# The causal mask of the diagonal score tiles: added by VectorE in PSUM instead of by a bf16 matmul with the identity

## The chip, the cores and the metric

The kernel runs on the 8 NeuronCores of one Trainium2 chip, each working on its own part of the tokens without talking to the others. The metric is the device time of the slowest core, in microseconds.

## The reference

Two transformer layers over 2048 tokens of width 256. Layer 0 has linear attention and a sparsified feed-forward. Layer 1, where the change lies, has causal softmax attention with 16 heads of 128 and a mixture of experts.

```python
def _L1_attn_ref(x, Wq, bq, Wk, bk, Wv, bv, Wo, bo):
    b, t, _ = x.shape                       # (2, 256) in the drawing, (1, 2048) in the call
    h, dh = (N_HEADS, D_HEAD)               # 16, 128
    scale = 1.0 / np.sqrt(dh).astype(np.float32)
    q = (x @ Wq + bq).reshape(b, h, t, dh)
    k = (x @ Wk + bk).reshape(b, t, h, dh).transpose(0, 2, 3, 1)
    v = (x @ Wv + bv).reshape(b, t, h, dh).transpose(0, 2, 1, 3)
    logits = jnp.einsum('bhtd,bhds->bhts', q, k) * scale
    mask = jnp.triu(jnp.full((t, t), -jnp.inf, dtype=x.dtype), k=1)
    weights = jax.nn.softmax(logits + mask, axis=-1)
    out = jnp.einsum('bhts,bhsd->bhtd', weights, v)
    out = out.transpose(0, 2, 1, 3).reshape(b, t, h * dh)
    return out @ Wo + bo
```

The query is reshaped straight to (head, token), so that 16 neighbouring query blocks of a token are tokens of one head, while the keys and values are laid out by head in the usual way.

## The kernel before

`layer0` computes the first layer on all cores alike, then the second norm, its transposes `xTh` and `xTl` (an fp32 value is kept as a high part and a low part in fp32r, and each product is made of the three matmuls of `PARTS`), and folds the key weights into the queries (`qkh`, `qkl`), so that scores are a product with the tokens themselves. `attention_and_outputs` is a second block of the program: it runs the attention loop, the value and output weights, the router and the experts.

The attention of a core consists of 32 row tiles of 128 rows, in two groups g of 16 (j = 0 to 15). Row tile j attends to the first j + 1 tiles of 128 tokens. They are joined into `steps`, 17 in all: step 0 has two tiles with j = 7; then for each group come seven pairs (j, 14 - j), each of 16 column tiles, which is 2048 columns and fills the four PSUM banks 0 to 3, and one step with j = 15 alone. In a pair the shorter tile stands first where j is 0 or 4, otherwise the longer one. `STEP_SECS` lists for each step the row tiles (sections) with their count u, j, g and the column tile at which each begins. `PIECES` cuts the sections at column 1024 (`PAIR`), the border between the two halves of a step.

The diagonal tile of a row tile is its last 128 columns. There the mask is added: 0 where the token may be seen, -1e30 elsewhere. It is the same [128, 128] matrix for every row tile, different on each core, and is loaded as `causal` by SyncE in layer 0. ScalarE casts it to bf16 (`czb`) and the identity too (`idb`, L787 and L788), and in `scores` TensorE closes each row tile with a matmul of the two that accumulates onto the scores (L1347). Each product of 512 columns or less has six matmuls (L1340), `tok, w` being what is read; the signal `s_ps` is raised once for each half of a step, after the second and the fourth bank.

Each engine has one queue, written out by hand.

- TensorE, for step i: `scores(i + 1, 0)` and `(i + 1, 1)`, which wait for the exponentials of the first half of step i (they read the same banks); `turn(i, 0)` and `(i, 1)`, transposes of the probabilities (L1361), into banks 4 and 5; `turn_out`, transposes of the outputs of step i - 1 (L1379); `scores(i + 1, 2)`; `turn(i, 2)` and `(i, 3)`, which wait for the low parts `pt_lo` of the transposes two before them; `scores(i + 1, 3)`; then `values(i, c)`, 48 matmuls of 256 columns (L1371). In step 0 the router's `logits` stand before the transposes, and `turn(0, 1)` waits until they are copied (`mx_set`).
- VectorE: the maxima over the first half of step i + 1 (`maximum`, L1658), the low parts `lo(i, 0)` and `lo(i, 1)` (L1688), the low parts of the outputs, sums and reciprocals, `lo(i, 2)` and `lo(i, 3)`, then the maxima over the second half and the biases `nb` (L1668, L1671). In step 0 the router's copy, maximum and subtraction (L1704, L1706, L1708) stand behind the first maxima. The order is written out from L1790 on.
- ScalarE: the high parts `hi` (L1528), the exponentials of step i + 1 (L1521), the scaled outputs (L1537).
- GpSimd: outside the loop's path, but at its start it adds the output bias to the residual (L1643), which waits for the loads of `bo1` and `tie`.

Bank (0, 1) of step 0, like (0, 0), is computed at the end of the layer-0 block by `first_scores`; the mask matmul for it is issued at the head of the second block. After the loop come the heads, the output weights, and 25 expert units (`up`, `down`), whose weights are loaded in turn into buffers that the loop frees.

Of the kernel before, what the change touches and what calls it, by code (L numbers as in the profile page):

```python
# [6 lines left out]
F32 = mybir.dt.float32  # L7
FR = mybir.dt.float32r
BF16 = mybir.dt.bfloat16
ALU = mybir.AluOpType  # L10
ACT = mybir.ActivationFunctionType
# [7 lines left out]
P = 128  # L19
T = 2048  # L20
D = 256
KT = D // P
# [38 lines left out]
PARTS = ((0, 0), (0, 1), (1, 0))  # L61
# [11 lines left out]
def addresses():  # L73
    at, a = {}, SBUF_START
    for name, kb in (("w0h", 32), ("w0l", 32), ("xTh", 16), ("xTl", 16), ("acc", 16), ("qkh", 32), ("qkl", 32), ("o32", 2), ("cst", 4),
                     ("stg", 12), ("resid", 2), ("ident", 0.5), ("xoh", 2), ("xol", 2), ("small", 0)):
        at[name] = a
        a += int(kb * 1024)

    a = at["qkh"]  # L80
    for name, kb in (("hsh", 8), ("hsl", 8), ("hh0", 8), ("hh1", 8), ("qp", 16), ("ab", 8), ("sg", 4), ("cnt", 4), ("win", 6)):
        at[name] = a
        a += kb * 1024
    at["xn"], at["ks"], at["mnk"], at["pr"] = at["hh1"], at["cnt"], at["win"], at["acc"]
    return at


AT = addresses()


def build(nc, d, ctab, out):

    with ExitStack() as top:
        def sem(name):
            return top.enter_context(nc.semaphore(name))

        m = {"ps": top.enter_context(nc.psum_tensor("ps", [P, 8, CH], F32))}
        m["wh"], m["wl"], m["xTh"], m["xTl"], m["acc"] = [nc.alloc_sbuf_tensor_at(n, s, t, offset=AT[n]) for n, s, t in (
            ("w0h", [P, W0_COLS], FR), ("w0l", [P, W0_COLS], FR), ("xTh", [P, KT, T], FR), ("xTl", [P, KT, T], FR), ("acc", [P, NT, D], F32))]
        m["qkh"], m["qkl"] = [nc.alloc_sbuf_tensor_at(n, [P, 2, KT, NT, P], FR, offset=AT[n]) for n in ("qkh", "qkl")]  # L100
        m["stg"], m["resid"], m["ident"] = [nc.alloc_sbuf_tensor_at(n, s, F32, offset=AT[n]) for n, s in (
            ("stg", [P, STAGES, STAGE]), ("resid", [P, OWN // P, D]), ("ident", [P, P]))]
        m["xoh"], m["xol"] = [nc.alloc_sbuf_tensor_at(n, [P, KT, OWN], FR, offset=AT[n]) for n in ("xoh", "xol")]
        m["czb"], m["idb"] = [nc.alloc_sbuf_tensor_at(n, [P, P], BF16, offset=AT["small"] + 2 * P * k) for k, n in enumerate(("czb", "idb"))]
        m["c_bf"] = sem("a_c_bf")
        m["causal"] = nc.alloc_sbuf_tensor_at("causal", [P, P], F32, offset=AT["o32"])
        layer0(nc, d, m, sem)
        attention_and_outputs(nc, d, m, ctab, out, sem)


def run_of(nc, at):

    def place(name, shape, dt):
        a = at[0]
        at[0] += -(-math.prod(shape[1:]) * (2 if dt == BF16 else 4) // 32) * 32
        assert at[0] <= SBUF_END
        return nc.alloc_sbuf_tensor_at(name, shape, dt, offset=a)

    return place


def half_of(h):

    return 1 - h // HG


def first_scores(nc, m):

    for c in range(2):
        n = 0  # L130
        for k in range(KT):
            for a, b in PARTS:
                qk, x = (m["qkh"], m["qkl"])[a], (m["xTh"], m["xTl"])[b]
                nc.tensor.matmul(m["ps"][:, c, :], qk[:, half_of(0), k, NT // 2 - 1, :], x[:, k, c * CH:(c + 1) * CH],
                                 start=n == 0, stop=n == KT * len(PARTS) - 1 and c == 0, skip_group_check=True)
                n += 1


def layer0(nc, d, m, sem):
# [6 lines left out]
    acc, resid, wh, wl, ident, ps, stg, xTh, xTl, qkh, qkl = [m[k] for k in (  # L146
        "acc", "resid", "wh", "wl", "ident", "ps", "stg", "xTh", "xTl", "qkh", "qkl")]
# [4 lines left out]
    small = run_of(nc, [AT["small"]])  # L152
# [69 lines left out]
    for n in range(1, NCH):  # L222
        u = n * NI0
# [40 lines left out]
    with nc.Block() as block:  # L264
# [336 lines left out]
        def _(act):  # L601
# [77 lines left out]
            def own_query(n):  # L679
                if n == 0:  # L680
                    act.wait_ge(c_in, 96)
                if n == 3:
                    act.wait_ge(qk_ps, HW)
                for p in range(QP):
                    act.wait_ge(lq_ps, n * QP + p + 1)
                    nc.scalar.activation(query_out(n, p), ps[:, pair("lq", n) + p, :], ACT.Identity, bias=bq[:, p:p + 1]).then_inc(lq_rdy, 1)

            def key_fold_hi(n):
                if n == 0:
                    act.wait_ge(hs_lo, NCH * NI0)  # L690
                if n == 2:
                    act.wait_ge(y_ps, downs(2 * NCH - 1))
                for h in range(n * HW, (n + 1) * HW):
                    act.wait_ge(qk_ps, h + 1)
                    nc.scalar.activation(key_out(qkh, h), keyed(h), ACT.Copy).then_inc(qk_hi, 1)
# [87 lines left out]
            key_fold_hi(1)  # L783
            second_input_hi(3)
            key_fold_hi(2)
            act.wait_ge(causal_in, 16)
            nc.scalar.activation(m["czb"][:], m["causal"][:], ACT.Copy).then_inc(m["c_bf"], 1)  # L787
            nc.scalar.activation(m["idb"][:], ident[:], ACT.Copy).then_inc(m["c_bf"], 1)  # L788
            own_query(3)
            key_fold_hi(3)  # L790

# [309 lines left out]
def attention_and_outputs(nc, d, m, ctab, out, sem):  # L1101
# [3 lines left out]
    xTh, xTl, wh, wl, qkh, qkl, xoh, xol, resid, ident, ps = [m[k] for k in (  # L1105
        "xTh", "xTl", "wh", "wl", "qkh", "qkl", "xoh", "xol", "resid", "ident", "ps")]
# [9 lines left out]
    STEP_SECS, count = [], 0  # L1116
    for step in steps:
        secs, at = [], 0
# [7 lines left out]
    PAIR = 2 * CH  # L1126
# [20 lines left out]
    CSLOTS = 4  # L1147
    small = run_of(nc, [AT["small"] + 4 * P])
    qp = nc.alloc_sbuf_tensor_at("pr", [P, KT, T], F32, offset=AT["pr"])
    czb, idb, c_bf = m["czb"], m["idb"], m["c_bf"]  # L1150
    mx = small("mx", [P, 2, 3], F32)
    nb = small("nb", [P, 2, 2], F32)
    rs = small("rs", [P, N, 3], F32)
# [1 line left out]
    o32, cst = [nc.alloc_sbuf_tensor_at(n, s, F32, offset=AT[n]) for n, s in (("o32", [P, 2, D]), ("cst", [P, CSLOTS, OWN]))]  # L1155
# [1 line left out]
    pth, ptl = [w[:, QW:QW + NT * P].rearrange("p (t x) -> p t x", t=NT) for w in (wh, wl)]  # L1157
    pr = [qp[:, k, :] for k in range(2)]
    xT, w, qk, pt = (xTh, xTl), (wh, wl), (qkh, qkl), (pth, ptl)
    (s_ps, mx_rdy, nb_rdy, ex_rdy, sum_rdy, ri_rdy, pT_ps, pt_hi, pt_lo, pv_ps, o_rdy, oT_ps, oT_hi, oT_lo) = [sem("t_" + s) for s in (  # L1160
        "s_ps mx_rdy nb_rdy ex_rdy sum_rdy ri_rdy pT_ps pt_hi pt_lo pv_ps o_rdy oT_ps oT_hi oT_lo").split()]

    estg = m["stg"]
    cT32 = small("cT32", [P, MT, P], F32)
# [89 lines left out]
    def flat(a, b):  # L1254
        return ps[:, 0:TC, :].rearrange("p a b -> p (a b)")[:, a:b]

    def exps(i, end):

        return cumx[i] + sum(a < end for _, a, _ in PIECES[i])
# [8 lines left out]
    def place(x, j, g):  # L1268
        return x[:, 1 - g, :, j, :]

    with nc.Block() as block:
# [53 lines left out]
        def _(pe):  # L1325
            def scores(i, c):
                if i:

                    pe.wait_ge(ex_rdy, exps(i - 1, (c // 2 + 1) * PAIR))
                for u, j, g, at in STEP_SECS[i]:  # L1330
                    a, b = max(at * P, c * CH), min((at + j + 1) * P, (c + 1) * CH)
                    if a >= b:
                        continue
                    tok, w = a - at * P, max(b - a, 2 * P)
                    ends = b == (at + j + 1) * P
                    n = 0
                    for k in range(KT):
                        for x, y in PARTS:
                            if (i, c) != (0, 1):
                                e = nc.tensor.matmul(flat(a, a + w), place(qk[x], j, g)[:, k, :], xT[y][:, k, tok:tok + w],  # L1340
                                                     start=n == 0, stop=n == 5 and not ends, skip_group_check=True)
                            n += 1
                    if ends:
                        if i == 0:
                            pe.wait_ge(c_bf, 2)

                        e = nc.tensor.matmul(flat(b - P, b), idb[:], czb[:], start=False, stop=True, skip_group_check=True)  # L1347
                if c % 2:
                    e.then_inc(s_ps, 1)

            def turn(i, c):
# [302 lines left out]
        def _(dve):  # L1654
            def maximum(i, x):
                k, a, b = PIECES[i][x]
                dve.wait_ge(s_ps, 2 * i + a // PAIR + 1)
                nc.vector.tensor_reduce(mx[:, i % 2, x:x + 1], flat(a, b), AX.X, ALU.max).then_inc(mx_rdy, 1)  # L1658

            def bias(i, q):  # L1660
# [35 lines left out]
            def maxima(i, q):  # L1696
                for x, (_, a, _) in enumerate(PIECES[i]):
                    if a // PAIR == q:
                        maximum(i, x)
# [86 lines left out]
            def hidden_lo(u):  # L1786
                dve.wait_ge(h_hi, u + 1)
                nc.vector.tensor_tensor(hl[:, u % HSLOTS, :], weighted(u), hh[:, u % HSLOTS, :].bitcast(F32), ALU.subtract).then_inc(h_lo, 1)

            maxima(0, 0)  # L1790
            bias(0, 0)
            maxima(0, 1)
# [140 lines left out]
```

## Time and profile before

| | |
|---|---|
| median of 2 runs | 609.99 us (598.81 to 621.17) |
| the profiled execution, its own time | 579.12 us |
| its span, slowest core (core 0) | 577.3 us |
| spans of the 8 cores | 567.0 to 577.3 us |
| mean granted TensorE clock | 0.994 to 0.999 |
| TensorE matmul busy | 553.5 us, 96% |
| VectorE busy | 337.3 us, 58% |
| ScalarE busy | 290.8 us, 50% |
| GpSimd busy | 107.3 us, 19% |

The attention loop takes the time from about 254 us to 492 us of the span; layer 0 lies before it, the heads and the experts behind it. In the rows below the columns of a timeline are start and duration in us, engine, line, operation, output and inputs with their shapes, how many instructions the row joins, and, in brackets, how long the engine was idle before it and what ended that. A matmul's duration contains the pipeline behind it, so that neighbours overlap: what an instruction takes of the engine is read from the distance between starts.

### The profile page before, as it was taken

How to read it: one execution, taken by the hardware profiler on the slowest of the kernel's cores; microseconds unless marked ns; L12 is line 12 of the kernel's file. 1: busy time of each engine (PE TensorE's matmuls, PEld its weight loads, DVE VectorE, ACT ScalarE, POOL GpSimd, SP SyncE). 2: the span in 40 equal slices, each digit the busy share in tenths (PEclk: the TensorE clock that was granted, in tenths of full speed). 3: DMA queues.
4: the chain of work that ended last, by engine and by line, in shares of the span. 5: the costliest groups of instructions: out<-in, count | busy, mean ns of one | idle time of the engine just before them, and what ended most of it. 6: DMA issues, size and time to landing. Idle time of an engine off the chain costs nothing.

```text
span 577.3 us, 9320 instructions; the slowest of 8 cores (567.0 to 577.3 us)
## 1 busy us (share of the span) xinstructions
PE 553.5 (96%) x3600; PEld 497.8 (86%) x3600; DVE 337.3 (58%) x668; ACT 290.8 (50%) x545; POOL 107.3 (19%) x65
## 2 busy tenths in 40 slices
PE   4789999999999999989999999999999999998996
PEld 3678878988888889778999999999999999998996
DVE  5755389978978884735444554454444443743443
ACT  2688743357247254654444444434444445864562
POOL 0128512010010000910110000000000000345782
PEclk9899999999999999999999999999999999998999
DMA  7802021000000000113011000000001002426870
GB/s 150 257 4 74 1 92 37 0 6 0 1 6 0 2 10 0 42 23 113 1 38 37 0 1 2 1 1 0 2 4 37 1 22 62 129 94 187 237 231 19
DMA packets 15422, 27.78 MB, mean 48 GB/s; under 512 B 2433, under 2 KB 9362, under 8 KB 15378
## 3 DMA queue, kind: packets, MB, share of 16 engines
q1 hardware_dynamic: 15378, 27.18, 16.8%
q8 instruction: 29, 0.48, 0.3%
q14 instruction: 15, 0.12, 0.1%
HBM read 26.63 MB, written 0.28 MB: 47 GB/s over the span
## 4 chain that ended last, share of the span: by engine, by line
PE 52%; DMA 1%; DVE 1%; ACT 0%; issue 0%; DVEq 0%; ACTq 0%
PE ps L1371 17%; PE ps L1340 16%; PE ps L1452 6%; PE ps L1361 5%; PE ps L1462 3%; PE ps L1416 2%; PE ps L1430 2%; DMA pr<-in_wexp 1%; PE ps L1379 1%; PE ps L1347 0%; ACT w0h L1555 0%; DVE w0l L1688 0%; DVE mx L1658 0%; DVE sc L1708 0%; ACT w0h L1528 0%
## 5 line engine op out<-in xcount | busy, mean ns | idle before, releaser
L1658 DVE TENSOR_REDUCE mx<-ps 128x1 f32<-128x1024 f32 (+7 forms) x48 | 42.5, 910 | 106.3 <-PE ps L1340 100.7
L1371 PE MATMUL ps<-w0h 128*128 128x256 f32 x272 | 78.2, 288 | 0.0
L1371 PE MATMUL ps<-w0h,w0l 128*128 128x256 f32 x272 | 76.9, 283 | 0.0
L1371 PE MATMUL ps<-w0l,w0h 128*128 128x256 f32 x272 | 76.9, 283 | 0.0
L1528 ACT ACTIVATE w0h<-ps 128x512 fp32r<-128x512 f32 x68 | 37.3, 595 | 61.0 <-PE ps L1361 60.8
L1651 POOL TENSOR_TENSOR w0l<-pr,w0h 128x768 fp32r<-128x768 f32 x14 | 26.7, 1913 | 205.3 <-ACT w0h L1555 205.3
L1521 ACT ACTIVATE pr<-ps,nb 128x1024 f32<-128x1024 f32 (+7 forms) x48 | 41.1, 863 | 39.6 <-DVE nb L1668 33.7
L1340 PE MATMUL ps<-xTh,qkh 128*128 128x512 f32 (+2 forms) x156 | 60.7, 389 | 0.0
L1340 PE MATMUL ps<-xTh,qkl 128*128 128x512 f32 (+2 forms) x156 | 56.8, 364 | 0.0
L1340 PE MATMUL ps<-xTl,qkh 128*128 128x512 f32 (+2 forms) x156 | 56.7, 363 | 0.0
L455 PE MATMUL ps<-xTh,w0h 128*128 128x512 f32 x128 | 52.3, 409 | 0.0
L1371 PEld LDWEIGHTS ps<-w0h 128*128 128x128 f32 x272 | 52.2, 192 | 0.0
L1371 PEld LDWEIGHTS ps<-w0l,w0h 128*128 128x128 f32 x272 | 52.1, 191 | 0.0
L1371 PEld LDWEIGHTS ps<-w0h,w0l 128*128 128x128 f32 x272 | 52.0, 191 | 0.0
L1688 DVE TENSOR_TENSOR w0l<-ps,w0h 128x512 fp32r<-128x512 f32 x68 | 43.8, 684 | 13.2 <-ACT w0h L1528 13.2
L455 PE MATMUL ps<-xTh,w0l 128*128 128x512 f32 x128 | 50.0, 391 | 0.0
L455 PE MATMUL ps<-xTl,w0h 128*128 128x512 f32 x128 | 49.9, 390 | 0.0
L1361 PE MATMUL ps<-ident,pr 128*128 128x128 f32 x272 | 35.9, 273 | 0.9 <-DVE w0l L1688 0.8
L1361 PEld LDWEIGHTS ps<-ident,pr 128*128 128x128 f32 x272 | 31.2, 140 | 5.1 <-issue 2.0
L641 ACT ACTIVATE sg<-ps 128x512 f32<-128x512 f32 x32 | 19.1, 595 | 29.1 <-PE ps L455 28.6
L1340 PEld LDWEIGHTS ps<-xTh,qkl 128*128 128x128 f32 x156 | 29.3, 188 | 4.6
L918 DVE TENSOR_TENSOR win<-ab 128x1536 bf16<-128x1536 f32 (+2 forms) x24 | 30.1, 1308 | 4.6 <-ACT ab L652 4.6
(235 smaller groups left out, 1332.7 us busy)
## 6 DMA issues: line engine op xcount, KB each, us to landing
pr<-in_wexp SPq DMA_DIRECT2D x14, 384.0 KB, 5.3
stg<-in_wexp SPq DMA_DIRECT2D x11, 384.0 KB, 5.4
stg<-in_w SPq DMA_DIRECT2D x6, 512.0 KB, 9.0
stg<-in_wk SPq DMA_DIRECT2D x4, 512.0 KB, 5.0
stg<-in_wv SPq DMA_DIRECT2D x4, 512.0 KB, 8.4
stg<-in_wo SPq DMA_DIRECT2D x4, 512.0 KB, 4.3
acc<-in_x SPq DMA_DIRECT2D x3, 512.0 KB, 12.8
cst<-ctab SPq DMA_DIRECT2D x8, 128.0 KB, 5.0
```

The source lines that it names most:

```text
L455: e = nc.tensor.matmul(ps[:, pair("gu", u) + g, :], w[a][:, o:o + P], x[b][:, k, cols(n)], start=c == 0, stop=c == 5)
L641: nc.scalar.activation(sg[:, i % 2, :], ps[:, pair("gu", u), :], ACT.Silu).then_inc(sg_rdy, 1)
L918: nc.vector.tensor_tensor(win[:, o:o + c, :], ab[:, a:a + 1, :].broadcast_to([P, c, CH]), ab[:, a + 1:4, :], ALU.is_ge).then_inc(win_rdy, 1)
L1340: e = nc.tensor.matmul(flat(a, a + w), place(qk[x], j, g)[:, k, :], xT[y][:, k, tok:tok + w], start=n == 0, stop=n == 5 and not ends, skip ...
L1361: e = nc.tensor.transpose(ps[:, turned(c), k * P:(k + 1) * P], pr[i % 2][:, t * P:(t + 1) * P], ident[:])
L1371: e = nc.tensor.matmul(ps[:, 6 + u % 2, 0:D], pt[a][:, t, :], w[b][:, token_tile(t - at):token_tile(t - at) + D], start=t == at and k == 0 ...
L1452: e = nc.tensor.matmul(ps[:, bank(u), z * OWN:(z + 1) * OWN], ring[a][u % RING][:, c + k * P:c + (k + 1) * P], xo[b][:, k, :], start=i == ...
L1521: nc.scalar.activation(pr[i % 2][:, a:b], flat(a, b), ACT.Exp, bias=nb[:, i % 2, k:k + 1], scale=SCALE, accum_out=rs[:, i, x:x + 1]).then_ ...
L1528: nc.scalar.activation(pth[:, c * TC:(c + 1) * TC, :], ps[:, turned(c), :].rearrange("p (t x) -> p t x", x=P), ACT.Copy).then_inc(pt_hi, 1)
L1651: nc.gpsimd.tensor_tensor(b, staged(2 * NW + u), a.bitcast(F32), ALU.subtract).then_inc(u_lo, 1)
L1658: nc.vector.tensor_reduce(mx[:, i % 2, x:x + 1], flat(a, b), AX.X, ALU.max).then_inc(mx_rdy, 1)
L1688: nc.vector.tensor_tensor(ptl[:, c * TC:(c + 1) * TC, :], ps[:, turned(c), :].rearrange("p (t x) -> p t x", x=P), pth[:, c * TC:(c + 1) * ...
```

## The change

The mask is no longer added by TensorE. `causal` stays in fp32 and is placed where `czb` and `idb` were; the two casts and the 32 matmuls are gone. VectorE adds `causal` to the last 128 columns of a row tile in PSUM ahead of the maximum over the piece that ends there, signals `cz_rdy`, and waits for that signal before the maximum. `s_ps` now comes from the last score matmul, and bank (0, 1) of step 0 has no signal in the second block any more; the maximum over the first half of step 0 waits for nothing but the load of the mask. The exponentials read the banks after the maxima, as before.

```diff
@@ build
-        m["czb"], m["idb"] = [nc.alloc_sbuf_tensor_at(n, [P, P], BF16, offset=AT["small"] + 2 * P * k) for k, n in enumerate(("czb", "idb"))]
-        m["c_bf"] = sem("a_c_bf")
-        m["causal"] = nc.alloc_sbuf_tensor_at("causal", [P, P], F32, offset=AT["o32"])
+        m["causal"] = nc.alloc_sbuf_tensor_at("causal", [P, P], F32, offset=AT["small"])
@@ first_scores
-                                 start=n == 0, stop=n == KT * len(PARTS) - 1 and c == 0, skip_group_check=True)
+                                 start=n == 0, stop=n == KT * len(PARTS) - 1, skip_group_check=True)
@@ layer0, ScalarE
             key_fold_hi(2)
-            act.wait_ge(causal_in, 16)
-            nc.scalar.activation(m["czb"][:], m["causal"][:], ACT.Copy).then_inc(m["c_bf"], 1)
-            nc.scalar.activation(m["idb"][:], ident[:], ACT.Copy).then_inc(m["c_bf"], 1)
             own_query(3)
@@ attention_and_outputs, TensorE, scores
-                    ends = b == (at + j + 1) * P
                     n = 0
                     for k in range(KT):
                         for x, y in PARTS:
                             if (i, c) != (0, 1):
                                 e = nc.tensor.matmul(flat(a, a + w), place(qk[x], j, g)[:, k, :], xT[y][:, k, tok:tok + w],
-                                                     start=n == 0, stop=n == 5 and not ends, skip_group_check=True)
+                                                     start=n == 0, stop=n == 5, skip_group_check=True)
                             n += 1
-                    if ends:
-                        if i == 0:
-                            pe.wait_ge(c_bf, 2)
-
-                        e = nc.tensor.matmul(flat(b - P, b), idb[:], czb[:], start=False, stop=True, skip_group_check=True)
-                if c % 2:
+                if c % 2 and (i, c) != (0, 1):
                     e.then_inc(s_ps, 1)
@@ VectorE
             def maximum(i, x):
                 k, a, b = PIECES[i][x]
-                dve.wait_ge(s_ps, 2 * i + a // PAIR + 1)
+                if i or a >= PAIR:
+                    dve.wait_ge(s_ps, 2 * i + a // PAIR)
+                u, j, g, at = STEP_SECS[i][k]
+                if b == (at + j + 1) * P:
+                    nc.vector.tensor_tensor(flat(b - P, b), flat(b - P, b), causal[:], ALU.add).then_inc(cz_rdy, 1)
+                    dve.wait_ge(cz_rdy, u + 1)
                 nc.vector.tensor_reduce(mx[:, i % 2, x:x + 1], flat(a, b), AX.X, ALU.max).then_inc(mx_rdy, 1)
@@
+            dve.wait_ge(causal_in, 16)
             maxima(0, 0)
```

## Rows read from the trace of the kernel before

**Rows 1.** The page: TensorE's busy time, the chain by engine, an issue group.
```profile
PE 553.5 (96%) x3600; PEld 497.8 (86%) x3600; DVE 337.3 (58%) x668; ACT 290.8 (50%) x545; POOL 107.3 (19%) x65
...
PE 52%; DMA 1%; DVE 1%; ACT 0%; issue 0%; DVEq 0%; ACTq 0%
...
pr<-in_wexp SPq DMA_DIRECT2D x14, 384.0 KB, 5.3
```

**Rows 2.** Table by stretches: busy us (instructions) of each engine, clock, DMA.
```profile
262.50:486.00 223.50, 222.63 (x1581) 203.88 (x1580) 106.51 (x242) 102.86 (x228) 5.81 (x3) 1.00 0.06 18
```

**Rows 3.** The chain that ended last, in order of time: start us, us, what.
```profile
267.00 5.80 PE ps L1371 x48
272.80 2.75 PE ps L1340 x12
...
519.31 8.07 DMA pr<-in_wexp
```

**Rows 4.** The mask matmuls' line: duration ns min/median/max, first and last start.
```profile
L1347 PE MATMUL ps<-czb,idb x32: 216/230/232, 254.0 to 475.2; 128*128 128x128 bf16 x32
```

**Rows 5.** Timeline of TensorE where scores pass to values.
```profile
391.31 0.28 PE L1340 MATMUL ps<-xTh,qkl 128*128 128x256 f32 x1
391.43 0.23 PE L1347 MATMUL ps<-czb,idb 128*128 128x128 bf16 x1
391.47 0.36 PE L1371 MATMUL ps<-w0h 128*128 128x256 f32 x1
391.67 0.28 PE L1371 MATMUL ps<-w0l,w0h 128*128 128x256 f32 x1
```

**Rows 6.** Timeline of TensorE where a mask matmul stands ahead of transposes.
```profile
305.69 0.40 PE L1340 MATMUL ps<-xTh,qkl 128*128 128x512 f32 x1
...
306.00 1.04 PE L1361 MATMUL ps<-ident,pr 128*128 128x128 f32 x8
```

**Rows 7.** Timeline of ScalarE at the end of layer 0.
```profile
243.87 0.30 ACT L787 ACTIVATE czb<-causal 128x128 bf16<-128x128 f32 x1
...
245.74 1.30 ACT L686 ACTIVATE lq<-ps,bq 128x512 f32<-128x512 f32 x2 [1.36 <-PE ps L521]
```

**Rows 8.** Groups of VectorE by form: busy us, mean ns | idle before, releaser.
```profile
L1843 DVE TENSOR_TENSOR ps<-ps,pr 128x256 f32<-128x256 f32 x25 | 10.8, 432 | 35.8 <-ACT pr L1567 35.7
...
L1658 DVE TENSOR_REDUCE mx<-ps 128x1 f32<-128x256 f32 x4 | 1.7, 420 | 0.1
...
L1658 DVE TENSOR_REDUCE mx<-ps 128x1 f32<-128x128 f32 x4 | 1.2, 291 | 7.4 <-PE ps L1340 7.3
```

**Rows 9.** Timeline of VectorE, GpSimd and TensorE in the first step.
```profile
260.54 1.29 DVE L1658 TENSOR_REDUCE mx<-ps 128x1 f32<-128x128 f32 x2 [0.40 <-PE ps L1340]
...
262.03 0.19 DVE L1706 TENSOR_REDUCE m<-lg 128x2 f32<-128x32 f32 x1
262.24 1.28 POOL L1643 TENSOR_TENSOR resid<-resid,bo 128x512 f32<-128x512 f32 x1 [5.82 <-DMA tie<-in_tie]
262.25 1.32 DVE L1708 TENSOR_TENSOR sc<-lg,m 128x32 f32<-128x32 f32 x1
...
264.32 1.22 PE L1361 MATMUL ps<-ident,pr 128*128 128x128 f32 x8 [0.15 <-DVE w0l L1688]
```

**Rows 10.** Timeline from the second half's maxima to the next scores.
```profile
391.77 1.29 DVE L1658 TENSOR_REDUCE mx<-ps 128x1 f32<-128x768 f32 x2 [0.21 <-PE ps L1347]
...
393.34 1.12 ACT L1521 ACTIVATE pr<-ps,nb 128x1024 f32<-128x1024 f32 x1 [2.61 <-DVE nb L1668]
...
397.31 0.40 PE L1340 MATMUL ps<-xTh,qkh 128*128 128x512 f32 x1
```

**Rows 11.** Timeline where a row tile ends in the first half.
```profile
373.15 1.29 DVE L1658 TENSOR_REDUCE mx<-ps 128x1 f32<-128x128 f32 x2 [6.94 <-PE ps L1340]
...
374.35 1.28 DVE L1688 TENSOR_TENSOR w0l<-ps,w0h 128x512 fp32r<-128x512 f32 x2
...
375.64 1.04 PE L1361 MATMUL ps<-ident,pr 128*128 128x128 f32 x8
```

More of the change, by code:

```diff
@@ L1149, in attention_and_outputs @@
     qp = nc.alloc_sbuf_tensor_at("pr", [P, KT, T], F32, offset=AT["pr"])
-    czb, idb, c_bf = m["czb"], m["idb"], m["c_bf"]
+    causal, causal_in = m["causal"], m["causal_in"]
     mx = small("mx", [P, 2, 3], F32)
@@ L1159, in attention_and_outputs @@
     xT, w, qk, pt = (xTh, xTl), (wh, wl), (qkh, qkl), (pth, ptl)
-    (s_ps, mx_rdy, nb_rdy, ex_rdy, sum_rdy, ri_rdy, pT_ps, pt_hi, pt_lo, pv_ps, o_rdy, oT_ps, oT_hi, oT_lo) = [sem("t_" + s) for s in (
-        "s_ps mx_rdy nb_rdy ex_rdy sum_rdy ri_rdy pT_ps pt_hi pt_lo pv_ps o_rdy oT_ps oT_hi oT_lo").split()]
+    (s_ps, cz_rdy, mx_rdy, nb_rdy, ex_rdy, sum_rdy, ri_rdy, pT_ps, pt_hi, pt_lo, pv_ps, o_rdy, oT_ps, oT_hi, oT_lo) = [sem("t_" + s) for s in (
+        "s_ps cz_rdy mx_rdy nb_rdy ex_rdy sum_rdy ri_rdy pT_ps pt_hi pt_lo pv_ps o_rdy oT_ps oT_hi oT_lo").split()]
     estg = m["stg"]
```

## Prediction

> **What bounds the kernel now.** I read the page first: TensorE is busy for 96% of the span, and the chain that ended last lies on TensorE wherever it can be followed, with 1% on VectorE and 1% on a DMA [rows 1]. The second view is the table by stretches: in the attention loop after its first step TensorE is busy for 222.63 of 223.50 us and VectorE for 106.51 [rows 2]. So in this loop nothing but TensorE's own stream sets the time, and an instruction taken from it is worth what it adds to the spacing of that stream, as long as nothing else comes late. The third view is the chain in order of time: 48 value matmuls of 256 columns take 5.80 us, that is 0.121 us each, and 12 score matmuls of 512 columns 2.75 us, that is 0.229 us each [rows 3]. These spacings, not the durations (a 256-column matmul is drawn 0.28 us long), are the currency of the sum.
>
> **What the change removes on TensorE.** 32 bf16 mask matmuls, one for each of the 32 row tiles, from 254.0 us to 475.2 us [rows 4]. Each is drawn 230 ns long, but they overlap their neighbours. At one place [rows 5] the last score matmul of 256 columns starts at 391.31, the mask matmul at 391.43, the first value matmul at 391.47 and the second at 391.67. From 391.31 to 391.67 are 0.36 us; two plain intervals would be 2 x 0.121 = 0.24. The price is 0.12 us, of which only 0.04 lies between the mask matmul and the next start, and 0.08 in a late second start: the stream pays for going to the bf16 pair and back. I compared the starts around all 32 in the same way. 29 cost 0.12 to 0.13 us, taken as 0.125. Two stand ahead of transposes: the last 512-column matmul starts at 305.69 and the transposes at 306.00, 0.31 instead of 0.229, so 0.08 each [rows 6]. The first of all, at the head of the block, costs 0.04 to its next start and about 0.08 in the second, taken as 0.11. Sum: 29 x 0.125 + 2 x 0.08 + 0.11 = 3.9 us.
> Bounds of this term: 32 x 0.04 = 1.3 us if the late second start comes from something that stays, and 32 x 0.23 = 7.4 us if the whole drawn duration came free [rows 4]. I take the spacing, since it is measured where the instruction stands, and the plain switch from scores to values is not seen anywhere without it.
> The Trainium skill (TensorE: Matmul & The Clock Gate, section Back-to-back issue gap) gives about 81 ns as the sustained spacing of a weight load and matmul pair of 128 columns. By it the sum would be 32 x 0.081 = 2.6 us. The trace has 0.12 for this pair among fp32 neighbours, and I go by the trace.
>
> **What it removes on ScalarE.** Two casts of 0.30 us each ahead of the last own query. That query then waited 1.36 us for TensorE [rows 7], which is more than what is taken away by none: the engine only waits longer. Gain nothing. If that cover were gone it would be 0.6 us, once.
>
> **What it adds on VectorE.** 32 additions, PSUM plus SBUF into PSUM, 128 x 128. The same form with 256 columns takes 432 ns, and 128 columns less are worth 420 - 291 = 129 ns by the reduce of 256 and of 128 columns [rows 8], so 0.30 us. The reduce now waits for the add on its own engine; such a dependent pair shows 0.03 us (a reduce from 262.03 to 262.22, its reader at 262.25) [rows 9]. Together 0.33 us an addition, 10.6 us of VectorE time in all, in a loop where it idles for over half [rows 2]. Bounds: 0.29 as a bare reduce of the width, and 1.32 as the one small operation that ran beside GpSimd [rows 9].
> Who waits for it. *Second half of a step* (27 of the additions; mostly two a step, one behind the other). There the reduces start at 391.77, the first exponential at 393.34 and runs 1.12 us, to 394.46; the scores of the next step, which need it, start at 397.31 behind 48 value matmuls [rows 10]. Room 2.85 us, additions 2 x 0.33 = 0.66. The later exponentials of the step are read only after those scores. Behind it on ScalarE stand the scaled outputs, of which the last waits for the value matmuls anyway. Cost nothing; without this cover it would be 0.66 a step, some 10 us. *First half* (four steps where a row tile ends in the first 1024 columns, and step 0). VectorE goes from the reduces straight to the low parts of the transposed probabilities, which free the PSUM banks for the next transposes. The reduces start at 373.15, the two low parts end at 375.63; the transposes that need the first start at 375.64 [rows 11], and those that need the second four transposes later, about 376.1. The first low part ends near 375.0. Rooms are 0.6 and 0.45 us against 0.33. Cost nothing, with 0.1 us to spare.
> *The first step* is different. There the reduces of step 1 start at 260.54, and behind them VectorE copies the router logits, subtracts their maximum and only then makes the low part for which TensorE waits at 264.32 [rows 9]. So here VectorE is the path. The three mask matmuls ahead save 0.11 + 2 x 0.125 = 0.36 us, the one addition in this place costs 0.33; the subtraction is moreover held for 1.32 us beside a GpSimd addition that starts at 262.24, whose time a DMA sets. I take the saving of these three as lost: -0.36.
> The opening reduce of step 0 no longer waits for the first mask matmul, so its addition starts earlier by about what it lasts. The mask's tile only moves to another place in SBUF; its load is issued at the old place in the queue. No DMA and no queue order changes.
>
> **The sum.** 3.9 - 0.36 = 3.5 us. All loads after the loop wait for work of the loop or for buffers that it frees, so the end moves with it. Against the profiled execution, 577.3 us span and 579.1 in its time: 575.6, a ratio of 0.994. The two timed runs are 598.81 and 621.17, median 609.99, so well above the profiled one; the same ratio gives 606.3.
>
> **The rivals.**
> *GpSimd out of the way.* If the logit subtraction slips ahead of the GpSimd addition (they start 0.01 us apart [rows 9]), the low part comes over 1 us earlier, the add is absorbed and the three savings count: with the shortened wait of about 0.3 us, 3.9 + 0.3 = 4.2 us gained. Two starts 0.01 us apart can go either way.
> *The whole matmul comes free,* 7.4 us gained. Against it: the spacing shows half of it at most [rows 5].
> *The gain is lost in the tail.* On the slowest core the chain holds one expert weight load of 8.07 us [rows 3], where the page has 5.3 us as the median of such loads [rows 1]. The tail starts earlier on all cores with other phases between them. One more such landing costs 2.8 us, and two turn 3.5 gained into 2.1 lost, a time 0.4% above before. It decides from the second late landing on. For it: the loads of eight cores meet there; against it: the phases between the cores stay as they are.
> *The addition becomes the path* (the other side, over 2%). Place: the second half of each of 16 steps. It needs over 2.85 / 2 = 1.43 us for an addition with its wait; at 1.32, the worst row, it is still hidden. At 2.0 us the cost is 16 x (4.0 - 2.85) = 18 us, less 3.5: 15 us slower. Against it: the same form with twice the columns takes 0.43 beside a running TensorE [rows 8].
>
> **How the numbers follow.** Forecast (3 to 4 us gained) 0.60, GpSimd out of the way 0.15, whole matmul free 0.05, lost in the tail 0.16, addition on the path 0.04. The time is that of the first, 606.3. A measurement of this kernel can tell some 2% from no change; 3.5 us are 0.6%. Within 2%: all but the last rival and the chance that scatter alone moves the median, 0.91; faster by over 2% 0.05; slower by over 2% 0.04. By mechanism alone the range is 602.6 (7.4 us gained) to 612.2 (2.1 lost). The two runs lie 2% to each side of their median and the profiled one 5% below, so a median of few runs widens it to 586 to 619.
>
> **What would show it.** Right: the plain spacing of 0.12 us where scores pass to values, each step of the loop shorter by about 0.25 us, additions of 0.30 us, no wait of TensorE for an exponential, and the wait near 264 us as before. Wrong: a late second start that stays without the mask matmul (then 1.3 us), additions over 1.4 us, a wait of the transposes for the low part in the four first-half steps, or a tail that is longer by a load.

## The result, and the profile after

The changed kernel takes 575.85 us as the median of 28 runs (571.95 to 611.06), the kernel before 595.61 us as the median of 27 (575.91 to 645.93). Executions of both kernels come in two groups, a fast one from 572 to 579 us and a slow one from 593 us up, in which two or more cores have a lower granted clock, and as 19 of the 28 runs were fast and only 11 of the 27 before, the medians are not to be compared and the ratio is taken over the fast runs alone. It is 0.9951, 95% interval 0.9929 to 0.9972: a gain of 0.5%, clear of zero and inside the 2% that count as the same. The profiled execution took 574.90 us, with a span of 573.1 us (core 3).

The page of the changed kernel, answering [rows 1]: the engines' busy time and the chain.

```profile
PE 547.4 (96%) x3568; PEld 494.6 (86%) x3568; DVE 345.4 (60%) x700; ACT 289.5 (51%) x543; POOL 107.4 (19%) x65
...
PE 54%; issue 1%; DVE 1%; ACT 0%; DVEq 0%
```

TensorE has 32 matmuls less, VectorE 32 instructions more, and the chain is still TensorE's. ScalarE, without the two casts, waits longer for TensorE before the last own query, 1.76 us instead of the 1.36 of [rows 7] (timeline of core 3):

```profile
244.16 1.30 ACT L684 ACTIVATE lq<-ps,bq 128x512 f32<-128x512 f32 x2 [1.76 <-PE ps L519]
```

Where scores pass to values, answering [rows 5] (timeline of TensorE on core 3):

```profile
387.47 0.28 PE L1334 MATMUL ps<-xTl,qkh 128*128 128x256 f32 x1
387.59 0.28 PE L1334 MATMUL ps<-xTh,qkl 128*128 128x256 f32 x1
387.71 0.28 PE L1360 MATMUL ps<-w0h 128*128 128x256 f32 x1
387.83 0.28 PE L1360 MATMUL ps<-w0l,w0h 128*128 128x256 f32 x1
```

The starts are 0.12 us apart right through. The late second start of [rows 5] is gone with the bf16 matmul, so it did belong to it. It does not belong to bf16 alone: behind transposes the second start is late by the same 0.08 us, 0.20 instead of 0.12, in the changed kernel too (timeline of core 3, the first two score matmuls behind transposes):

```profile
386.19 0.36 PE L1334 MATMUL ps<-xTh,qkh 128*128 128x256 f32 x1
386.39 0.28 PE L1334 MATMUL ps<-xTl,qkh 128*128 128x256 f32 x1
```

The additions, by line (durations in ns, minimum, median, maximum):

```profile
L1650 DVE TENSOR_TENSOR ps<-ps,causal x32: 288/300/300, 252.3 to 470.5; 128x128 f32<-128x128 f32 x32
```

They take the 0.30 us that was worked out from [rows 8]. What they delay, in a step where two row tiles end in the second half (timeline of core 3, answering [rows 10]):

```profile
278.71 0.30 DVE L1650 TENSOR_TENSOR ps<-ps,causal 128x128 f32<-128x128 f32 x1
279.05 0.96 DVE L1652 TENSOR_REDUCE mx<-ps 128x1 f32<-128x768 f32 x1
279.92 0.29 DVE L1650 TENSOR_TENSOR ps<-ps,causal 128x128 f32<-128x128 f32 x1
280.25 0.42 DVE L1652 TENSOR_REDUCE mx<-ps 128x1 f32<-128x256 f32 x1
...
280.96 1.12 ACT L1510 ACTIVATE pr<-ps,nb 128x1024 f32<-128x1024 f32 x1 [3.10 <-DVE nb L1662]
281.97 0.19 ACT L1510 ACTIVATION_READ_ACCUMULATOR pr<-ps,nb 128x1 f32 x1
...
284.20 0.40 PE L1334 MATMUL ps<-xTh,qkh 128*128 128x512 f32 x1
```

Between the end of the exponential's accumulator read at 282.16 and the scores at 284.20 TensorE still has 2.0 us in hand.

Three stretches of TensorE's stream say where the time went. They are cut at starts of matmuls: the *head* from the first score matmul after the block's beginning to the first value matmul, the *loop* from there to the last value matmul, and the *tail* from the first expert matmul to the last. The stretch between loop and tail is 21.3 to 21.4 us in every profile. The first and last starts are rows of the views by line, for the kernel before on core 0 and after on core 3:

```profile
L1371 PE MATMUL ps<-w0h x272: 278/283/363, 266.8 to 491.9; 128*128 128x256 f32 x136
...
L1371 PE MATMUL ps<-w0h,w0l x272: 278/283/287, 267.1 to 492.1; 128*128 128x256 f32 x136
```

```profile
L1334 PE MATMUL ps<-xTh,qkh x156: 277/389/478, 252.4 to 469.5; 128*128 128x512 f32 x108, 128*128 128x256 f32 x32, 128*128 128x384 f32 x16
...
L1360 PE MATMUL ps<-w0h x272: 277/283/287, 264.9 to 486.7; 128*128 128x256 f32 x136
...
L1360 PE MATMUL ps<-w0h,w0l x272: 278/283/287, 265.2 to 486.9; 128*128 128x256 f32 x136
```

Before, 492.1 - 266.8 = 225.3 us; after, 486.9 - 264.9 = 222.0. The same over all eight cores:

| us | before | after |
|---|---|---|
| head | 12.2 to 12.3 on five cores, 12.5 on two, 12.8 on core 0 | 12.4 to 12.5 on all |
| loop | 225.2 to 225.3 | 222.0 to 222.1 |
| head and loop | 237.5 to 238.1 | 234.5 to 234.6 |
| tail | 54.7 to 60.6 | 54.7 to 60.6 |

The loop is shorter by 3.3 us on every core. The head is 0.2 us longer than on the five shortest cores before. The net is 3.0 us on those cores, 3.6 on core 0. On cores 0, 3 and 7 of both kernels TensorE also waits once in the loop, 0.6 us, for a low part near its end; the change does not touch that. The spans of the two slowest cores, 577.3 us on core 0 before and 573.1 on core 3 after, differ by 4.2 us: 3.6 from head and loop, 1.6 because the head begins at 252.4 instead of 254.0 us, less 1.3 for a longer tail (60.5 against 59.2), and 0.3 behind it. The begin of the head lies between 250.0 and 254.0 us before and between 249.9 and 253.7 after. The tail differs by up to 6 us from core to core in both kernels, with the same ends of its range.

### The profile page after: what moved, and what is told of

Same layout as the page of the kernel before. It is cut to its first block, busy times and chain, and to the rows that moved or that the text cites. A ratio compares the mean times of both kernels' runs of the same rounds, so it can differ in the third digit from the quotient of the medians.

```text
span 573.1 us, 9286 instructions; the slowest of 8 cores (563.6 to 573.1 us)
## 1 busy us (share of the span) xinstructions
PE 547.4 (96%) x3568; PEld 494.6 (86%) x3568; DVE 345.4 (60%) x700; ACT 289.5 (51%) x543; POOL 107.4 (19%) x65
## 4 chain that ended last, share of the span: by engine, by line
PE 54%; issue 1%; DVE 1%; ACT 0%; DVEq 0%
PE ps L1360 17%; PE ps L1334 16%; PE ps L1441 7%; PE ps L1350 5%; PE ps L1451 3%; PE ps L1405 2%; PE ps L1419 2%; PE ps L1368 1%; PE ps L1379 0%; DVE mx L1652 0%; ACT pr L1510 0%; PE ps L1429 0%; DVE w0l L1682 0%; ACT w0h L1517 0%; DVE pr L1850 0%
## 5 line engine op out<-in xcount | busy, mean ns | idle before, releaser
L1360 PE MATMUL ps<-w0h 128*128 128x256 f32 x272 | 76.9, 283 | 0.0
L1517 ACT ACTIVATE w0h<-ps 128x512 fp32r<-128x512 f32 x68 | 37.2, 596 | 59.2 <-PE ps L1350 59.0
L1682 DVE TENSOR_TENSOR w0l<-ps,w0h 128x512 fp32r<-128x512 f32 x68 | 43.6, 683 | 12.1 <-ACT w0h L1517 12.1
L1838 DVE TENSOR_TENSOR ps<-ps,pr 128x256 f32<-128x256 f32 x25 | 10.8, 432 | 37.2 <-ACT pr L1556 37.2
```

What stands on the lines that cost most here:

```text
L1360: e = nc.tensor.matmul(ps[:, 6 + u % 2, 0:D], pt[a][:, t, :], w[b][:, token_tile(t - at):token_tile(t - at) + D], start=t == at and k == 0 ...
L1517: nc.scalar.activation(pth[:, c * TC:(c + 1) * TC, :], ps[:, turned(c), :].rearrange("p (t x) -> p t x", x=P), ACT.Copy).then_inc(pt_hi, 1)
L1682: nc.vector.tensor_tensor(ptl[:, c * TC:(c + 1) * TC, :], ps[:, turned(c), :].rearrange("p (t x) -> p t x", x=P), pth[:, c * TC:(c + 1) * ...
```

## The experiments

Each was read by the same stretches. The loop agrees within 0.1 us from core to core, where the interval of a timed ratio is 1 to 2 us to each side. There is one profile of each run. Ratios are against the kernel before on the same chip; the runs without one were timed once or twice.

**Without the additions.**

```diff
-                if b == (at + j + 1) * P:
-                    nc.vector.tensor_tensor(flat(b - P, b), flat(b - P, b), causal[:], ALU.add).then_inc(cz_rdy, 1)
-                    dve.wait_ge(cz_rdy, u + 1)
```

> The changed kernel without the 32 additions on VectorE (and so without any mask: this part of the computation is left out). Measured on each core between three starts on TensorE: from the first score matmul of the second block to the first value matmul (the head, 12.5 us in the changed kernel, 12.3 on the undisturbed cores of the kernel before) and from the first to the last value matmul (the loop, 222.0 after, 225.3 before). Theory, the additions are hidden in the loop and cost only in the head: loop 222.0 as with them, head 12.0 to 12.2, all together 0.3 to 0.5 us shorter than the changed kernel, ratio to before about 0.994. Rival, the additions slow the stream of TensorE in the loop, in its PSUM or by late signals: loop shorter than 221.5.

Loop 221.9 to 222.0 us, head 12.1 to 12.2 on seven cores; ratio 0.9913 (0.9878 to 0.9949), which overlaps that of the changed kernel. The 32 additions cost at most 0.1 us in the loop and 0.3 to 0.4 in the head. Core 3 had a head of 13.2 us, from a cause of its own (timeline; POOL is GpSimd):

```profile
255.96 1.26 POOL L1632 TENSOR_TENSOR resid<-resid,bo 128x512 f32<-128x512 f32 x1 [3.31 <-DMA tie<-in_tie]
256.05 1.22 DVE L1789 TENSOR_TENSOR wgl<-wg,wgh 128x32 fp32r<-128x32 f32 x1 [1.39 <-ACT wgh L1572]
...
257.41 0.25 PE L1379 MATMUL ps<-wgh,xoh 128*128 128x16 f32 x1 [1.07 <-DVE wgl L1789]
```

This is the hold of [rows 9] on another operation: VectorE's low part of the router weights takes 1.22 us instead of 0.19, until GpSimd is done, and TensorE waits 1.07 us.

**Additions and mask matmuls together.** In the kernel before, with `causal = czb`, and with a wait for the casts ahead of the first addition:

```diff
                 dve.wait_ge(s_ps, 2 * i + a // PAIR + 1)
+                u, j, g, at = STEP_SECS[i][k]
+                if b == (at + j + 1) * P:
+                    nc.vector.tensor_tensor(flat(b - P, b), flat(b - P, b), causal[:], ALU.add).then_inc(cz_rdy, 1)
+                    dve.wait_ge(cz_rdy, u + 1)
```

> The kernel before with its mask matmuls kept and the VectorE additions put in as well (the mask is added twice; the addition reads the bf16 copy of it). Theory, additions are free in the loop: loop 225.3 us as before, head 12.5 to 12.8 against 12.3. Rival, additions cost the stream about as much each as the mask matmuls: loop 228 us or more.

Loop 225.4 to 225.5 us, head 12.9 to 13.7. The loop took the additions for 0.1 to 0.2 us. The head grew by 0.6 us and more, above what was expected: here the first addition also stands behind the mask matmul, so that it delays the first exponential, for which TensorE waits 0.3 us. On cores 0 and 3 the low part of the router weights was held beside GpSimd as well (0.98 and 1.26 us instead of 0.19), and on cores 1 and 4 the subtraction of the router's maximum (1.02 and 1.22 us).

**The mask matmul twice.** In the kernel before:

```diff
-                        e = nc.tensor.matmul(flat(b - P, b), idb[:], czb[:], start=False, stop=True, skip_group_check=True)
+                        for last in (False, True):
+                            e = nc.tensor.matmul(flat(b - P, b), idb[:], czb[:], start=False, stop=last, skip_group_check=True)
```

> The kernel before with the mask matmul issued twice in a row at each of the 32 places. Theory, most of a mask matmul's price is a fixed one for going from the fp32 pairs to a bf16 pair and back, and the matmul itself adds about 0.04 to 0.06 us to the spacing: loop 225.3 + 29 x 0.05 = 226.8 us. Rival, each such matmul costs its full 0.12 us: loop 225.3 + 29 x 0.12 = 228.8. Second rival, a further one is hidden under the switch: loop 225.3.

Loop 227.0 to 227.1 us on all cores. At one place (timeline of TensorE on core 4, the two bf16 matmuls joined in one row):

```profile
388.62 0.28 PE L1340 MATMUL ps<-xTh,qkl 128*128 128x256 f32 x1
388.74 0.29 PE L1348 MATMUL ps<-czb,idb 128*128 128x128 bf16 x2
388.84 0.36 PE L1372 MATMUL ps<-w0h 128*128 128x256 f32 x1
389.04 0.28 PE L1372 MATMUL ps<-w0l,w0h 128*128 128x256 f32 x1
```

From 388.62 to 389.04 are 0.42 us, against 0.36 with one mask matmul and 0.24 with none. The second costs 0.06 us, 1.7 us over the 29 places; the first cost 0.12. So about half of a mask matmul's price is its own, and half is paid once for leaving the stream of score and value matmuls and coming back to it.

**The router weights' high part early.** In the changed kernel, on ScalarE:

```diff
-            for x in range(len(PIECES[0])):
-                exp(0, x)
-            for i in range(N):
-                if i == 0:
-                    act.wait_ge(wg_in, 16)
-                    nc.scalar.activation(wgh[:], wg[:], ACT.Copy).then_inc(wg_hi, 1)
+            exp(0, 0)
+            act.wait_ge(wg_in, 16)
+            nc.scalar.activation(wgh[:], wg[:], ACT.Copy).then_inc(wg_hi, 1)
+            exp(0, 1)
+            for i in range(N):
```

The wait that it is aimed at, in the changed kernel (timeline of core 0):

```profile
254.75 1.12 ACT L1510 ACTIVATE pr<-ps,nb 128x1024 f32<-128x1024 f32 x1 [1.99 <-DVE nb L1665]
...
255.86 0.22 ACT L1572 ACTIVATE wgh<-wg 128x32 fp32r<-128x32 f32 x1
256.11 0.19 DVE L1792 TENSOR_TENSOR wgl<-wg,wgh 128x32 fp32r<-128x32 f32 x1 [1.39 <-ACT wgh L1572]
...
256.45 0.25 PE L1379 MATMUL ps<-wgh,xoh 128*128 128x16 f32 x1 [0.22 <-DVE wgl L1792]
```

> The changed kernel with ScalarE's high part of the router weights moved ahead of the second exponential of step 0, where ScalarE stands idle for 2 us. In the changed kernel the router's matmuls wait 0.22 us for VectorE's low part of these weights, which waits for ScalarE, which is behind the exponential that the addition of step 0 made late. Theory, this wait is the whole loss of the head: head 12.3 us instead of 12.5, loop 222.0, time 0.2 us less than the changed kernel. Rival, the head is set by the maxima of step 1 with their addition and the copy of the logits behind them: head stays 12.5.

Head 12.3 us and loop 222.0 to 222.1 on all eight cores, as expected. In place of the wait for the router weights there is now one that the changed kernel does not have (timeline of TensorE on core 0), that of the transposes for the copied logits:

```profile
258.50 0.63 PE L1350 MATMUL ps<-ident,pr 128*128 128x128 f32 x4 [0.16 <-DVE lg L1697]
```

The ratio, 0.9901 (0.9861 to 0.9940), overlaps that of the changed kernel: 0.2 us are not to be seen in a time.

**The additions of the second half three times and six times.** In the changed kernel, 3 or 6 for n:

```diff
                 if b == (at + j + 1) * P:
-                    nc.vector.tensor_tensor(flat(b - P, b), flat(b - P, b), causal[:], ALU.add).then_inc(cz_rdy, 1)
-                    dve.wait_ge(cz_rdy, u + 1)
+                    for again in range(n if a >= PAIR else 1):
+                        nc.vector.tensor_tensor(flat(b - P, b), flat(b - P, b), causal[:], ALU.add).then_inc(cz_rdy, 1)
+                        cz[0] += 1
+                        dve.wait_ge(cz_rdy, cz[0])
```

> The changed kernel with each addition of the second half of a step issued three times in a row (27 of the 32 places; the further ones add the mask once more). Each more costs VectorE 0.33 us, so in the ten steps where two row tiles end there the first exponential comes 4 x 0.33 = 1.3 us later than in the changed kernel. Theory, room there is 2.85 - 0.66 = 2.2 us before TensorE needs it: loop (first to last value matmul) 222.0 us as in the changed kernel, head 12.5 to 12.9. Rival, the additions already stand near the edge: 1 us or more in each of ten steps, loop 230 or more.

Loop 222.0 to 222.1 us: 54 more additions, 18 us more of VectorE's time, at no cost in the loop. The head is 13.1 to 13.2 us, above the 12.5 to 12.9 expected, and 14.7 on core 4, where the granted clock fell (see the last section).

> The same with six in a row: 10 x 0.33 = 3.3 us more in the ten steps, against 2.2 us of room. Theory: TensorE waits about 1.1 us in each of the ten for an exponential, nothing in the others, loop 222.0 + 11 = 233 us. Rival, the exponentials are not what TensorE waits for and VectorE has far more time: loop 222 to 223. Second rival, other waits add up behind it: loop over 240.

Loop 236.9 to 237.0 us, 15.0 more than the changed kernel, where 11 were expected. The waits of TensorE for exponentials on core 7, and one of the ten in the timeline:

```profile
PE ps L1334 <- ACT pr L1510: 11.9, 10, 1.2
```

```profile
403.13 1.11 ACT L1510 ACTIVATE pr<-ps,nb 128x1024 f32<-128x1024 f32 x1 [6.43 <-DVE nb L1666]
404.15 0.19 ACT L1510 ACTIVATION_READ_ACCUMULATOR pr<-ps,nb 128x1 f32 x1
...
404.39 0.50 PE L1334 MATMUL ps<-xTh,qkh 128*128 128x512 f32 x1 [1.19 <-ACT pr L1510]
404.73 0.40 PE L1334 MATMUL ps<-xTl,qkh 128*128 128x512 f32 x1
```

There are ten waits, one for each step in which two row tiles end in the second half. The room was 2.0 us, not 2.2. Some 0.1 us of that is the accumulator read: its row ends at 404.34, 0.1 us past the exponential's drawn end, and the scores start 0.05 us behind it. And a wait costs more than the idle time shown: the first start after it is 0.34 us ahead of the second instead of 0.23, and the idle time is counted from the drawn end of a matmul, 0.16 us after the next could have started. 1.2 + 0.16 + 0.11 = 1.5 us, ten times.

**The additions of the first half three times.** The same edit with `a < PAIR`.

> The changed kernel with each addition of the first half issued three times (5 places: step 0, step 1, and three steps inside the loop). Theory, the room before the transposes that reuse the bank of the second low part is 0.45 us, of which the one addition takes 0.33; two more at 0.66 make TensorE wait about 0.5 us in each of the three, with less in the one where the combine table is turned: loop 222.0 + 1.0 to 1.6 = 223.0 to 223.6. In the head, where VectorE is the path, 0.66 us for each of two additions partly in a row: head 13.2 to 13.8. Rival, the low parts have room too: loop 222.0.

Loop 223.5 to 223.6 us, head 13.6 to 13.7 (15.2 on core 2, where the granted clock fell to a mean of 0.67 from 261 to 264 us), both at the expected size. In the loop the size came about otherwise than expected: on core 3 there are two new waits, of 0.37 and 0.38 us, not three, and they cost some 0.75 us each. In a step whose first tile ends in the first half (timeline of core 3):

```profile
372.95 1.28 DVE L1686 TENSOR_TENSOR w0l<-ps,w0h 128x512 fp32r<-128x512 f32 x2
...
373.77 1.23 PE L1350 MATMUL ps<-ident,pr 128*128 128x128 f32 x8 [0.38 <-DVE w0l L1686]
```

The transposes wait for the low part that frees their bank, the wait that the prediction placed next in line.

**GpSimd's addition late, in the kernel before, and both edits of the head together.**

```diff
-            nc.gpsimd.tensor_tensor(resid[:], resid[:], bo1[:].unsqueeze(1).broadcast_to([P, MT, D]), ALU.add).then_inc(bo_add, 1)
             for k in range(EARLY):
                 pool.wait_ge(w_hi, k + 1)
                 a, b = split_at(k)
                 nc.gpsimd.tensor_tensor(b, staged(k), a.bitcast(F32), ALU.subtract).then_inc(w_lo, 1)
+            nc.gpsimd.tensor_tensor(resid[:], resid[:], bo1[:].unsqueeze(1).broadcast_to([P, MT, D]), ALU.add).then_inc(bo_add, 1)
```

> The kernel before with only GpSimd's addition of the output bias moved behind its first two weight pieces. In the kernel before the head is 12.8 us on core 0, 12.5 on cores 3 and 7 and 12.2 to 12.3 on the others. Theory, the excess on cores 0 and 7 is the router's subtraction held beside that GpSimd addition: head 12.2 to 12.3 us on all cores with an undisturbed clock (core 3 had no such overlap and may stay at 12.5), loop 225.3. Rival, the excess comes from elsewhere (late signals of the table load or the router's weights): some core still at 12.5 to 12.8.

Head 12.2 to 12.3 us on all eight cores, loop 225.3. So the longer heads of the kernel before were the hold beside GpSimd. Its rows name the operation held: the router's subtraction on cores 0 and 7 (1.32 and 1.13 us instead of 0.19), and on core 3, against what was expected, the low part of the router weights (0.49 us). A subtraction held for 0.45 or 0.47 us, on cores 1 and 2, cost the head nothing.

> The changed kernel with the router weights' high part ahead of the second exponential, and with GpSimd's addition of the output bias moved behind its first two weight pieces. Theory: on cores where that addition ran beside a VectorE operation with both operands in SBUF, that operation was held until it ended (1.22 us instead of 0.19, and TensorE 1.1 us behind it). With it moved the head is 12.3 us on all 8 cores, loop 222.0, and the time is 0.2 us under the changed kernel on most executions and up to 1 us where such a core is the slowest. Rival, the held operation only changes places, and one core in some runs has a longer loop by up to 1 us.

On the four cores that can be read, 0, 1, 6 and 7, head 12.3 and loop 222.0 us. The ratio was 0.9940 (0.9918 to 0.9963). Once more:

> The changed kernel with the router weights' high part early and GpSimd's addition late, once more, since in the first profile four cores ran at a lower granted clock. Theory: head 12.3 us and loop 222.0 on all 8 cores. Rival, the held operation comes back elsewhere: one core or more with a longer head or loop. Ratio to before 0.994 to 0.996.

Head 12.3 us (12.4 on one core), loop 222.0 to 222.1, ratio 0.9934 (0.9902 to 0.9965). This version is 0.2 us shorter in TensorE's stream than the changed kernel, and no VectorE operation in its head was found held. Against the changed kernel's 0.9951 the times do not tell them apart.

## Why the prediction was right or wrong

**The bound** was right. TensorE's stream sets the time of the loop, and spacing, not duration, was the measure to go by: 3.3 us came of the loop's 28 of the 32 matmuls, which are drawn with 7.4 us in all. **The casts** on ScalarE at nothing: right, the wait behind them grew from 1.36 to 1.76 us.

**The price of a mask matmul** was taken as 0.12 to 0.13 us. In the loop stand 28 of the 32 whole, and the late second start of one more; by the prediction's numbers that is 26 x 0.125 + 2 x 0.08 + 0.08 = 3.5 us, and 3.3 were measured, so that a place is worth 0.118 us. The lower bound, a late second start that stays, is refuted by the plain starts at 387.71 and 387.83, and the rival of the whole matmul free by the same 3.3 us.

**The additions in the loop** at nothing: right. The loop without them is 221.9 to 222.0 us, and it still is 222.0 with three times as many in the second half. The room of 2.2 us was 0.2 too large, half of it for the accumulator read, and the point from which an addition would decide was a little under the 1.43 us that was named; neither mattered at 0.33. The sum of the rival with the addition on the path is too large: it takes two additions in each of 16 steps, but only ten steps have two in their second half and six have one, so that at 2.0 us it would cost 10 x 1.15 = 11.5 us, less 3.5: 8 us, 1.4% and not over 2%. The order of what is late next held in both halves. That the loop's VectorE time is free up to such a room, and not up to its idle share, is what the run with six shows: its further additions, 3.3 us a step against 2.0 us of room, cost 15 us.

**The head** was the step with the wrong waiter. The prediction put VectorE, with the addition of step 1, the logits' copy and the low part, on the path, with 0.36 us saved and lost again. That was read from core 0, the only one of the eight on which TensorE waited for that low part, because of the held subtraction; after the change it waits there on none. Where nothing was held the head became 0.2 us longer. The addition of step 0's second half delays the second exponential, behind which ScalarE makes the high part of the router weights; VectorE's low part and the router's matmuls wait for that. Moved early, the 0.2 us are gone, and TensorE waits 0.2 us for the logits' copy instead. Nor were 0.36 us there to be saved: without any addition the head is 12.1 to 12.2 us, 0.1 less than before (0.04 us of the first mask matmul lie ahead of it). So the sum of 3.5 us was 3.0 on most cores: 0.2 from the price of the matmuls, the rest from the head. On core 0, the one predicted from, 3.6 us were gained, because the subtraction was not held this time (0.19 us on all eight cores): the rival with GpSimd out of the way came true there, for 0.6 us instead of 0.7 above the common gain. That is luck of one execution: a load sets when GpSimd's addition starts, and in the kernels with additions and mask matmuls together, and with the router weights early, the subtraction was held again on some cores. The bound of 1.32 us for an addition beside GpSimd was never reached: one started at 256.26 beside the GpSimd addition at 256.25 and took 0.30 us.

**Lost in the tail** did not happen as a whole: its range is 54.7 to 60.6 us in both kernels. But its scatter is larger than the change: on the slowest cores it was 1.3 us longer after, and in a later profile of the last version it reached 63.9 us on one core. Where that scatter comes from stays open; no run here was made for it.

**The ratio** of 0.994 lies inside the measured interval, and 3.5 us against 0.9951, some 2.8 us of 575. **The time** was wrong: 606.3 with a range of 586 to 619, where 575.85 was measured. The step that failed is the last of the sum, "the same ratio gives 606.3", and the range laid around it. It took as its base the median of two runs, 598.81 and 621.17, and set aside the third time at hand, the 579.12 of the profiled execution. Of the 27 runs of the kernel before eleven lie between 575.91 and 578.43, and their median is 595.61. Even that base gives only 592 with the predicted ratio. The other 16 us are no effect of the change that any run shows: 19 of the 28 runs of the changed kernel lie between 571.95 and 578.20, and its median falls among them. The step before it, 575.6 us, comes within 0.3 us of the measured median, in part by luck: its base of 579.12 lies above all of those eleven, and the middle one of the 19 is 574.19.

## What to carry to other kernels

On an engine that runs without gaps, price an instruction by the starts around it, once with and once without; a bf16 matmul in the fp32 stream of this kernel cost its own passage and about as much again for the break. An engine that idles half the time gives room only up to the next deadline, which is read as the end of the last thing that the waiting engine needs, signals and accumulator reads included. When something is added to one queue, follow every instruction behind it in the first step too, where small one-off work still stands in the queues of the loop.

## What the runs showed of the hardware

A VectorE operation on two tensors in SBUF that began while GpSimd's addition ran was held until that ended: 1.22 us for 32 columns instead of 0.19, and 1.32 us in [rows 9]. An operation on one tensor in SBUF was not. Both stand beside the same GpSimd addition in the kernel before (timeline of core 1): the reduce takes its 0.19 us, the subtraction lasts until 261.75, where the addition ends at 261.70.

```profile
260.44 1.26 POOL L1643 TENSOR_TENSOR resid<-resid,bo 128x512 f32<-128x512 f32 x1 [4.97 <-DMA tie<-in_tie]
...
261.08 0.19 DVE L1706 TENSOR_REDUCE m<-lg 128x2 f32<-128x32 f32 x1
261.30 0.45 DVE L1708 TENSOR_TENSOR sc<-lg,m 128x32 f32<-128x32 f32 x1
```

Additions and reduces that read PSUM were not held either (0.30 us for an addition). The Trainium skill (VectorE: DVE Perf Modes, section Why PSUM operands drop a tier) says that PSUM offers VectorE one read port where SBUF has two; whether the ports are what GpSimd holds, no run here shows.

A wait of TensorE can cost more than itself. In the run with six additions it waited 1.9 us in the head on cores 0 and 1 alike. On core 1 the granted clock then fell to half, 1.2 GHz; on core 0 it stayed at 2.4 GHz. The tables by stretches, first core 1, then core 0 (span, TensorE busy, weight loads, VectorE, ScalarE, GpSimd, granted clock, DMA share, GB/s):

```profile
258.00:261.00 3.00, 1.26 (x6) 0.69 (x4) 1.58 (x4) 1.32 (x3) 1.26 (x1) 1.00 0.95 228
261.00:264.00 3.00, 2.87 (x17) 2.90 (x18) 2.06 (x6) 0.00 (x0) 0.00 (x0) 0.65 0.79 269
264.00:268.00 4.00, 4.00 (x15) 3.31 (x14) 1.51 (x4) 1.20 (x2) 0.00 (x0) 0.50 0.02 7
```

```profile
258.00:261.00 3.00, 1.12 (x10) 0.99 (x9) 1.54 (x6) 1.32 (x3) 1.14 (x1) 1.00 0.93 145
261.00:264.00 3.00, 3.00 (x22) 2.62 (x22) 2.30 (x8) 1.09 (x2) 0.12 (x1) 1.00 1.08 359
264.00:268.00 4.00, 4.00 (x31) 3.74 (x29) 2.93 (x11) 1.55 (x4) 0.00 (x0) 1.00 0.10 24
```

The head was 17.3 us on core 1 and 14.1 on core 0, 3.2 us for the same wait. The head of 14.7 us on core 4 with three additions had such a stretch too, at 0.65, behind a wait of 0.9 us; core 1 waited as long in that run and kept 1.00. What decides whether the clock falls was not tried.
